# Expert layer on sorted tokens: rows sorted by expert through DRAM with GpSimd's indirect DMAs, one expert per tile

## The edit

The expert layer works on tokens sorted by expert. `sorted_rows` in DRAM has room for 4,096 rows of each expert (37,760 rows of 129 words: 128 channels and the token's number) and is first filled with rows that belong to nobody, 19.5 MB by one DMA that is issued during the first batch; GpSimd waits for it before the second. During the attention of batch b the norm, the gate, the argmax and the counting of places are done for batch b-1, and GpSimd writes its rows to their places by four indirect DMAs of 128 rows. After the last batch a table is worked out of which expert each of up to 39 tiles of 128 sorted rows belongs to. The tiles are fetched by 39 indirect DMAs with an index per row, and go in 10 groups of four through transpose, first layer, GELU, transpose and second layer. Each layer of a tile is one float32 matmul with the weights of its expert, whose number TensorE's sequencer loads into a register, and one small float32r matmul for the bias. The second norm follows, and 39 indirect DMAs write the rows to their tokens; rows of nobody fall outside the bounds and are dropped. Expert masks, picking, masked products and the halves of the expert weights are gone.

The core of the diff (not shown: tiles, semaphores, constants, ScalarE's copies and GELU of each group, the argmax, which is as before, the table of tiles, and the removed code):

```diff
+    TOKENS = B * S
+    WORK = TILES + E - 1
+    ROWS = E * TOKENS + WORK * P
+    ROW = C + 1
+    GROUPS = -(-WORK // NT)
+    FILL = 5
...
+            sp.wait_ge(fill_ready, 1)
+            sp.dma_start(sorted_rows.rearrange("(p r q) c -> p r (q c)", p=P, q=FILL),
+                         fill[:, :, :].rearrange("p q c -> p (q c)").unsqueeze(1).broadcast_to(
+                             [P, ROWS // (P * FILL), FILL * ROW])).then_inc(filled, 16)
...
+            sp.wait_ge(filled, 16)
+            sp.dma_start(w1_sb[:, :, :], W1).then_inc(w_loaded, 16)
+            sp.wait_ge(stored, 16 * WORK)
...
+                if not (isinstance(b, int) and b == 0):
+                    if p == 2:
+                        first_norm(b - 1, 0)
+                    if p == 6:
+                        send_rows(b - 1, (0, 1), 1)
+                    if p == 7:
+                        send_rows(b - 1, (2, 3), 2)
+            def first_norm(b, cell):
+                pool.wait_ge(aggr_ready, b + 1)
+                pool.tensor_tensor(rstd[:, :], aggr[:, :, 1], eps[:, :], ALU.add).then_inc(var1_ready, 1)
+                pool.tensor_tensor(negmean[:, :], zeros[:, :], aggr[:, :, 0], ALU.subtract).then_inc(mean1_ready, 1)
+                pool.wait_ge(var1_ready, b + 1)
+                pool.tensor_tensor(rstd[:, :], rstd[:, :], minus_half[:, :], ALU.pow).then_inc(rstd1_ready, 1)
+                pool.wait_ge(mean1_ready, b + 1)
+                pool.tensor_tensor(pool_carrier[:, 6:7], zeros[:, 0:1], zeros[:, 0:1], ALU.add)
+                wait_for(rstd1_ready, b + 1, 7)
+                for i in range(NT):
+                    pool.tensor_scalar(x1[:, i, 0:C], x1[:, i, 0:C], negmean[:, i:i + 1], rstd[:, i:i + 1], ALU.add, ALU.mult)
+                pool.tensor_copy(x1[:, :, C:ROW].bitcast(I32), ids[:, bass.ds(b * NT, NT)].unsqueeze(2)
+                                 ).then_inc(x1_ready, 1)
+            def send_rows(b, tiles, half):
+                wait_for(x1_ready, b + 1, 6 + 2 * half)
+                wait_for(place_ready, b + 1, 7 + 2 * half)
+                for i in tiles:
+                    pool.indirect_dma_start(sorted_rows[:, :], bass.IndirectOffsetOnAxis(place_int[:, i:i + 1], 0),
+                                            x1[:, i, :], None, bounds_check=ROWS - 1, oob_is_err=False
+                                            ).then_inc(rows_sent, 16)
...
+            for p in range(PAIRS):
+                step(0, p, before=p > 0, after=True)
+            pool.wait_ge(filled, 16)
+            with pool.Fori(1, B - 1) as b:
+                for p in range(PAIRS):
+                    step(b, p, before=True, after=True)
+            for p in range(PAIRS):
+                step(B - 1, p, before=True, after=p < PAIRS - 1)
+            first_norm(B - 1, 0)
+            send_rows(B - 1, (0, 1, 2, 3), 1)
...
+            def second_rstd(n):
+                tiles = group_of(n)
+                count = len(group_tiles(n))
+                pool.wait_ge(r_aggr, n + 1)
+                pool.tensor_tensor(rstd2[:, tiles], aggr2[:, tiles, 1], eps[:, 0:count], ALU.add).then_inc(var2_ready, 1)
+                pool.wait_ge(var2_ready, n + 1)
+                pool.tensor_tensor(rstd2[:, tiles], rstd2[:, tiles], minus_half[:, 0:count], ALU.pow
+                                   ).then_inc(rstd2_ready, 1)
+            def send_out(n):
+                pool.wait_ge(out_ready, n + 1)
+                for k in group_tiles(n):
+                    pool.indirect_dma_start(out, bass.IndirectOffsetOnAxis(xs[:, k, C:ROW].bitcast(U32), 0),
+                                            out_sb[:, k, :], None, bounds_check=TOKENS - 1, oob_is_err=False
+                                            ).then_inc(stored, 16)
+            def fetch_rows(n):
+                for k in group_tiles(n):
+                    pool.indirect_dma_start(xs[:, k, :], None, sorted_rows[:, :],
+                                            bass.IndirectOffsetOnAxis(row_i[:, k:k + 1], 0), bounds_check=ROWS - 1,
+                                            oob_is_err=False).then_inc(group_loaded[n], 16)
+            AHEAD = 4
+            pool.wait_ge(rows_known, 1)
+            pool.wait_ge(rows_sent, 16 * TILES)
+            for n in range(AHEAD):
+                fetch_rows(n)
+            for n in range(GROUPS):
+                second_rstd(n)
+                if n + AHEAD < GROUPS:
+                    fetch_rows(n + AHEAD)
+                if n > 0:
+                    send_out(n - 1)
+            send_out(GROUPS - 1)
...
+            def transpose_x1(b, t_no):
+                pe.wait_ge(x1_ready, b + 1)
+                for i in range(NT):
+                    last = pe.transpose(t_bank[t_no][:, i * P:(i + 1) * P], x1[:, i, 0:C], ident[:, :])
+                last.then_inc(x1T_psum, 1)
+            def gate_logits(b):
+                pe.wait_ge(x1T_copied, b + 1)
+                for i in range(NT):
+                    last = pe.matmul(logits_at[:, i, :], x1T[:, i * P:(i + 1) * P], wg_sb[:, :], start=True, stop=True)
+                last.then_inc(logits_psum, 1)
+            def count_places(b):
+                pe.wait_ge(chosen_ready, b + 1)
+                for i in range(NT):
+                    pe.matmul(place_at[:, i, :], ahead_of[:, :], chosen[:, i, :], start=True, stop=(i == 0))
+                    for j in range(i):
+                        pe.matmul(place_at[:, i, :], every[:, :], chosen[:, j, :], start=False, stop=(j == i - 1))
+                for i in range(NT):
+                    last = pe.matmul(total_at, every[:, :], chosen[:, i, :], start=(i == 0), stop=(i == NT - 1))
+                last.then_inc(place_psum, 1)
...
+                if has_values:
+                    pe.wait_ge(k_split, g + 2)
+                if not (isinstance(b, int) and b == 0):
+                    if p == 4:
+                        gate_logits(b - 1)
+                    if p == 5:
+                        count_places(b - 1)
                 pe.wait_ge(exp_ready, 8 * g + 4)
                 scores(par, 0, 1)
+                if not (isinstance(b, int) and b == 0):
+                    if p == 4:
+                        pe.wait_ge(argmax_step, 5 * (b - 1) + 1)
+                    if p == 5:
+                        pe.wait_ge(place_step, 4 * (b - 1) + 3)
...
+            transpose_x1(B - 1, 1)
+            gate_logits(B - 1)
+            count_places(B - 1)
+            def transposes_of(n, dst, src):
+                for i, k in enumerate(group_tiles(n)):
+                    last = pe.transpose(dst[:, i * P:(i + 1) * P], src(k), ident[:, :])
+                return last
+            def transpose_rows(n):
+                pe.wait_ge(group_loaded[n], 16 * len(group_tiles(n)))
+                if n >= 2:
+                    pe.wait_ge(xsT_copied, n - 1)
+                transposes_of(n, xsT_bank[n % 2], lambda k: xs[:, k, 0:C]).then_inc(xsT_psum, 1)
+            def layer_of(n, out_bank, a, w_sb, b_at):
+                for i, k in enumerate(group_tiles(n)):
+                    e = pe.value_load(expert_i[0:1, k:k + 1], min_val=0, max_val=E - 1)
+                    out_ap = out_bank[:, i * P:(i + 1) * P]
+                    pe.matmul(out_ap, two_ones[:, :], b_halves[:, bass.ds(e * (2 * P) + b_at, P)], start=True, stop=False)
+                    last = pe.matmul(out_ap, a[:, k, :], w_sb[:, bass.ds(e, 1), :].rearrange("p n c -> p (n c)"),
+                                     start=False, stop=True)
+                return last
+            def first_layer(n):
+                pe.wait_ge(xsT_copied, n + 1)
+                if n >= 2:
+                    pe.wait_ge(h_ready, n - 1)
+                layer_of(n, h_bank[n % 2], xsT, w1_sb, 0).then_inc(h_psum, 1)
+            def transpose_h(n):
+                pe.wait_ge(h_ready, n + 1)
+                if n >= 2:
+                    pe.wait_ge(hT_copied, n - 1)
+                transposes_of(n, hT_bank[n % 2], lambda k: h_sb[:, k, :]).then_inc(hT_psum, 1)
+            def second_layer(n):
+                pe.wait_ge(hT_copied, n + 1)
+                if n >= 2:
+                    pe.wait_ge(r_ready, n - 1)
+                layer_of(n, y_bank[n % 2], hT, w2_sb, P).then_inc(y2_psum, 1)
...
+            transpose_rows(0)
+            transpose_rows(1)
+            first_layer(0)
+            for n in range(GROUPS):
+                if n + 1 < GROUPS:
+                    first_layer(n + 1)
+                transpose_h(n)
+                if n + 2 < GROUPS:
+                    transpose_rows(n + 2)
+                second_layer(n)
...
+            def find_places(b):
+                dve.wait_ge(place_psum, b + 1)
+                dve.tensor_tensor(place[:, :, :], place_at, per_expert(next_row), ALU.add).then_inc(place_step, 1)
+                dve.wait_ge(place_step, 4 * b + 1)
+                dve.tensor_tensor(place[:, :, :], place[:, :, :], chosen[:, :, :], ALU.mult).then_inc(place_step, 1)
```

(148 more changed lines are left out.)

499 lines of the change are left out of this document (132 added, 367 removed).

## The program it belongs to

```python
def _L0_ffn_ref(x, Wg, bg, W1, b1, W2, b2):
    xf = x.reshape(-1, Hd)
    logits = xf @ Wg + bg
    gates = jax.nn.softmax(logits, axis=-1)
    idx = jnp.argmax(gates, axis=-1)
    h = jax.nn.gelu(jnp.einsum('th,ehi->tei', xf, W1) + b1, approximate=False)
    y = jnp.einsum('tei,eih->teh', h, W2) + b2
    out = jnp.take_along_axis(y, idx[:, None, None], axis=1)[:, 0, :]
    return out.reshape(B, S, Hd)
x = L0_attn_x
x = _layernorm(x + _L0_attn_ref(x, w_q, w_k, w_v, w_o), axis=-1)   # causal softmax attention
x = _layernorm(x + _L0_ffn_ref(x, Wg, bg, W1, b1, W2, b2), axis=-1)
```

## The kernel as it stood

| | |
|---|---|
| time, median of 3 runs | 944.53 us (944.47 to 948.74) |
| profiled execution, its own time | 947.65 us |
| its span | 945.7 us |
| TensorE busy | 864.9 us (91%), mean granted clock 0.963 |
| VectorE busy | 646.0 us (68%) |
| ScalarE busy | 571.8 us (60%) |
| GpSimd busy | 453.0 us (48%) |
| chain that ended last | TensorE 74%, VectorE 12%, issue 9%, ScalarE 2%, DMA 1%, GpSimd 1% |

### One profiled run, no edit

The page is one execution under the profiler, slowest core; times in us unless marked ns, Lnnn a source line. Parts: engine busy times, 40 slices in busy tenths (PEclk is TensorE's granted clock), DMA queues, the critical chain, the costliest instruction groups (busy, mean ns, idle before and its releaser), DMA issues.

```text
span 945.7 us, 18688 instructions
## 1 busy us (share of the span) xinstructions
PE 864.9 (91%) x5504; PEld 590.8 (62%) x5504; DVE 646.0 (68%) x2383; ACT 571.8 (60%) x1609; POOL 453.0 (48%) x880
## 2 busy tenths in 40 slices
PE   3998999989998999999899989999998589999895
PEld 2675766666676676666666766667665465566563
DVE  4676667747775777587657765775776446888875
ACT  4676667747774777577657765776686133333332
POOL 1566334433442444344334532443656346677764
PEclk8899999999999999999999999999999758999998
DMA  8100000000010000000000000001000000001001
GB/s 267 46 2 1 1 2 1 24 23 0 0 45 0 0 16 31 0 0 23 23 0 0 22 23 0 0 0 45 1 1 2 17 10 18 12 24 33 22 12 34
DMA packets 13344, 18.53 MB, mean 20 GB/s; under 512 B 1112, under 2 KB 6496, under 8 KB 13280
## 3 DMA queue, kind: packets, MB, share of 16 engines
q1 hardware_dynamic: 13280, 17.85, 5.7%
HBM read 7.36 MB, written 2.10 MB: 10 GB/s over the span
## 4 chain that ended last, share of the span: by engine, by line
PE 74%; DVE 12%; issue 9%; ACT 2%; DMA 1%; POOL 1%; DVEq 0%; SPq 0%; ACTq 0%; POOLq 0%
PE bank L478 15%; PE bank L471 15%; PE bank L486 12%; PE bank L443 7%; PE bank L444 6%; PE bank L445 6%; PE bank L635 4%; PE bank L636 3%; PE bank L637 3%; PE bank L655 3%; DVE bank L886 2%; DVE pT L900 1%; DVE negmax L886 1%; DMA wo_raw<-in_wo 1%; DVE o_lo L896 1%
## 5 line engine op out<-in xcount | busy, mean ns | idle before, releaser
L886 DVE CUSTOM_DVE_ANT_0 bank<-bank,mask 128x512 f32<-128x512 f32 (+3 forms) x512 | 244.2, 508 | 122.2 <-issue 122.1
L738 ACT ACTIVATE probs<-bank,negmax 128x512 f32<-128x512 f32 (+3 forms) x512 | 265.8, 527 | 57.0 <-DVE negmax L886 57.0
L351 POOL TENSOR_SCALAR probs<-probs,rsums 128x512 f32<-128x512 f32 (+3 forms) x512 | 264.2, 532 | 0.0
L345 POOL TENSOR_TENSOR pool_carrier<-zeros 128x1 f32<-128x1 f32 x192 | 37.0, 193 | 409.2 <-DVE rsums L892 409.2
L478 PE MATMUL bank<-ident,probs 128*128 128x128 f32 x1280 | 184.6, 282 | 22.4 <-DVE pT L900 20.7
L478 PEld LDWEIGHTS bank<-ident,probs 128*128 128x128 f32 x1280 | 143.6, 142 | 74.3 <-DVE pT L900 26.8
L900 DVE COPY pT<-bank 128x512 f32<-128x512 f32 (+1 forms) x192 | 123.9, 645 | 77.9 <-PE bank L478 77.9
L744 ACT ACTIVATE pT<-bank 128x512 f32<-128x512 f32 (+2 forms) x192 | 94.3, 491 | 98.8 <-PE bank L478 97.1
L486 PE MATMUL bank<-pT,v_sb 128*64 128x512 f32 (+3 forms) x1024 | 152.0, 439 | 0.6 <-ACT pT L744 0.5
L486 PEld LDWEIGHTS bank<-pT,v_sb 128*64 128x64 f32 x1024 | 68.2, 137 | 77.9 <-issue 59.6
L471 PE MATMUL bank<-k_hi,q_lo 64*128 64x512 f32 (+3 forms) x512 | 107.5, 417 | 0.3 <-ACT probs L738 0.3
(11 more groups left out here) (155 smaller groups left out, 1519.1 us busy)
## 6 DMA issues: line engine op xcount, KB each, us to landing
x_sb<-x_now SPq DMA_DIRECT2D x8, 256.0 KB, 2.3
out<-out_sb SPq DMA_DIRECT2D x8, 256.0 KB, 2.3
xT<-in_xT SPq DMA_DIRECT2D x1, 1792.0 KB, 10.9
x_now<-xT_hi SPq DMA_DIRECT2D x6, 256.0 KB, 2.3
x_now<-xT_lo SPq DMA_DIRECT2D x6, 256.0 KB, 2.4
x_next<-xT_hi SPq DMA_DIRECT2D x6, 256.0 KB, 2.3
x_next<-xT_lo SPq DMA_DIRECT2D x6, 256.0 KB, 2.8
w_raw<-in_W SPq DMA_DIRECT2D x2, 512.0 KB
```

What stands on the lines that cost most here:

```text
L351: pool.tensor_scalar(rows, rows, rsums[:, par, i, h:h + 1], 1.0, ALU.mult, ALU.mult).then_inc(normed, 1)
L738: act.activation(probs[:, par, h, rows_of(i)], s_bank[slot][h][:, 0:w], ACT.Exp, scale=-1.0, bias=negmax[:, par, i, h:h + 1], accum_out=su ...
L886: dve.tensor_tensor_reduce(out=s, in0=s, in1=mask[:, S - w:S], scale=-1.0, scalar=-MASKED, op0=ALU.add, op1=ALU.min, accum_out=negmax[:, p ...
```

## A guess before measuring

TensorE was taken to bound the attention, ending near 773 us, and GpSimd's indirect DMAs to order the stage behind: fetching from 799, 101 us of issues, 15 of norms, about 6 of drain, 921 us; range 872 to 980.

## Timing with the edit

Slower: a run takes 0.58% more time than it did.

The kernel takes 952.06 us (median of 18 runs) against 945.1 us before: a ratio of 1.0058, 95% interval 1.0041 to 1.0076. It is slower by 0.6%. The 0.6% rests on these 18 runs of each: beside the experiments the kernel before took 946.36 us (the first four) and 952.45 us (the last two) in the median, its runs lying between 942.5 us at a granted clock of 0.969 and 953.4 us at 0.956, so the experiments are read by their own times and stages rather than by ratios. The profiled execution's span is 951.7 us (945.7 us before).

The account below looks back on a forecast made before the run.

Parts of the forecast that it names:

- Work inside the attention: Attention, seven batches: 22 added TensorE instructions each, at most 6.2 us, put at 4.5 us a batch, 32 in all.
- The fill: First batch: filling 19.5 MB takes about 68 us at 287 GB/s and ends inside that batch, without a wait.
- The price of an indirect DMA: Stage after the attention: each of GpSimd's 39 fetches and 39 stores put at 1.3 us, 101 us together.
- two bounds: For an indirect DMA's price: a 0.53 us vector operation below and a 2.3 us landing above.
- The other way to a slow end: Last stage: 78 register loads stall TensorE's queue, 78 x 0.6 us more, about 968 us; slower overall had chance 0.28.
- The step that failed: Stage after the attention: GpSimd's indirect DMAs order it, 101 us of issues and 15 us of second norms.
- GpSimd's issues and norms: Last stage: 39 fetches and 39 stores at 1.3 us, 101 us; ten groups' second norms at 1.5 us, 15 us.
- The end: End of the kernel: about 6 us for the last group to drain, ending at 921 us.
- until the attention ends: Attention: with 32 us of added work it ends near 773 us, from about 741 us before.
- the way from the attention to the first fetch: After the attention: norm, gate, argmax, places, four sends and their landing, about 26 us, so fetching starts at 799.

Follow-up runs that it names:

- the first four: Against the changed kernel: bias split moved, 948.04 us; per-batch attention work left out, 913.52 us; last stage's bias matmuls left out, 932.73 us; fetches by SyncE, 941.45 us.
- the last two: Against the changed kernel: the 39 stores issued by SyncE, 933.59 us; 114 unused matmuls keeping TensorE busy up to the last stage, 949.17 us.

## Afterwards

### Why the prediction was wrong

The prediction was 921 us, faster by 2.5%; the kernel took 952.06 us, slower by 0.6%. In spans, the expert stage gave back 36.9 us (212.6 to 175.7 us behind the attention's last output) and the attention with its start grew by 42.9 us. **The main cause of the outcome is that the work moved into the attention costs 36 us there, which uses up what the shorter stage saves; and the stage saves no more than that because TensorE, which the forecast left out of it, sets its pace with 11.4 us for a group of four tiles, with GpSimd close to it at 11.8 us.** With the per-batch work left out of the attention for seven batches (the rest as it was), the attention's last output came 37.3 us earlier, and the kernel took 913.52 us (one run).

Point by point:

- **Work inside the attention: 32 us forecast, as TensorE's time for 22 more instructions in each of seven batches; near in size, by luck.** The seven batches grew by 36.9 us, from 621.1 to 658.0 us, and took 621.8 us with the work left out: it costs 36.2 us, 5.2 us a batch where 4.5 were forecast. But TensorE's instructions account for some 16 us of it (4.4 the transposes, 7.5 the gate, 4.2 the counting), half of the forecast. For 12.2 us, 1.75 us in every batch, TensorE stood still before its transposes until GpSimd had finished the norm, a wait for which the forecast had no term. And in four of the seven batches that step ran at a granted clock of 0.88 instead of 1.00 and took 13.8 us instead of 12.1 us, 7 us in all.
- **The start: forecast at nothing, it cost 5 to 6 us.** GpSimd splits the expert biases at the start, 2,048 elements on one partition, and while its subtraction ran for 4.55 us VectorE's `wk_lo` took 4.71 us instead of 0.42 us; the first projection began at 13.66 us instead of 7.82 us. With GpSimd told to wait until VectorE was done, `wk_lo` took 0.42 us again and the kernel 948.04 us, 1.0006 of the time before beside it (0.9977 to 1.0034) and 0.3% above the 945.1 us of the result: the start is what takes the outcome past half a per cent. The Trainium skill (SBUF — State Buffer, "SBUF: two separate sides") says that a VectorE operation with two SBUF inputs and a GpSimd operation that reads SBUF exclude each other: whichever starts first keeps the other out for the whole instruction. The trace agrees, 4.71 us beside 4.55 us, and in two runs where VectorE was first GpSimd took 5.4 to 5.5 us.
- **The fill: forecast as free, right.** 67.5 us from issue to landing against 68 us forecast, and the first step of the second batch took 17.2 us, 17.1 us before. It was near: the fill landed at 118.2 us, and the first batch's last output was rounded at 118.0 us.
- **The price of an indirect DMA: 1.3 us guessed between two bounds, right by luck.** 1.28 to 1.30 us from one to the next, 78 of them about 101 us. The other way to a slow end that the prediction named, the 78 register loads, did not come about: only 4.2 us of TensorE's idle time before its matmuls in the stage is put down to its own issuing, and without the bias matmuls, but with every load, the groups followed each other at 8.9 to 9.0 us at 1.2 GHz where GpSimd was not in the way. They are near, though: in that run, while the clock was back at 2.4 GHz for a few us, the tiles followed each other at 0.77 us, with 0.28 us of idle time for issuing before each.
- **The step that failed: the stage as GpSimd's chain alone.** The sum added GpSimd's issues and norms (116 us) and left TensorE out. GpSimd's own work was about that, 114 us, but it also waited 23.3 us for TensorE. TensorE waited for eight tiles to be fetched before its first layer, needed 17 us from there to the first group's result, and then 11.4 us per group: eight times 1.13 us for a tile and layer (0.40 us of it the bias matmul), eight transposes at 0.21 us, and gaps. This is its time at 1.2 GHz, and the forecast had no term for it. Taking 31 us of bias matmuls from TensorE shortened the stage by 15.6 us and left GpSimd as the limit; taking the 39 fetches, some 50 us, from GpSimd shortened it by 11.3 us, and taking the 39 stores by 13.8 us, at the end of the stage; both left the 11.37 us from group to group as they were. So TensorE paces the changed kernel's groups, and GpSimd is the next limit 0.4 us above; it orders the stage only before the first group and behind the last.
- **The clock: no term either.** It was 1.2 GHz from 787 us, when TensorE had begun to wait for norm, gate and places, to the end. Filling those waits with unused matmuls brought it into the stage at 2.4 GHz, but it was down again from 823 us and the stage took 172.7 us instead of 175.7 us: the stage's own instruction stream, busy 28 of 30 us by the records, did not hold the higher level. What it would take at 2.4 GHz no run shows.
- **The end: 6 us forecast for the last group to drain, 9.3 us measured behind GpSimd's last store**: 1.1 us until it landed, then 8 us of GpSimd's closing drain.

The sum again, in spans: 921 forecast; 11 more until the attention ends (6 in the first batch, most of it the start, and 5 in the seven others); 5 less for the way from the attention to the first fetch (21 us instead of 26); 23 more for GpSimd's waits for TensorE; 3 more at the end; 1 less of norms: 952.

What stays open is why the clock falls in some batches and not in others. The step in which the loop turns is longer (on average 14.5 us after, 13.5 us before) mostly by it: after, it took 12.8 to 12.9 us at a granted clock of 1.00 and 15.3 to 15.7 us at 0.78; before, 11.9 to 12.8 us at 1.00 and 14.2 to 14.3 us at 0.88.

### What to carry to other kernels

Work taken out of a stage and hidden in an earlier one is only hidden if that stage's bounding engine has room: here TensorE was 95% busy in the attention, and the work with its 22 small TensorE instructions cost 5.2 us per batch, less than half of it their own time. Look for the waits that such work brings: 1.75 us a batch went to one wait for another engine's norm. Before a new stage is priced by its most unusual engine, write down the time per group of each engine, at the clock the stage will have; with limits of 11.4 and 11.8 us, 31 us taken from the one bought 15.6 us here, and 50 us taken from the other 11 to 14 us, none of it between the groups; and the filling of the pipeline comes on top. And look at who runs at the start: a GpSimd operation on a single partition held VectorE up here for the 4.55 us that it ran.

### What the runs showed of the hardware

GpSimd's closing drain goes by the number of indirect DMAs in the program, not by when the last one was issued. All of them move 128 rows, so these runs don't tell the number of DMAs from the number of rows. The drain's record in the changed kernel (it begins at 936.3 us, while GpSimd still has stores to issue, and lasts 15.19 us):

```profile
L45 POOLq DRAIN  x1: 15187/15187/15187, 936.3 to 936.3; - x1
```

Time from GpSimd's last operation to the end of its drain:

| run | indirect DMAs | drain | per DMA |
|---|---|---|---|
| changed kernel, and the runs with the bias split moved, without bias matmuls, and with TensorE kept busy | 110 | 9.07 us | 0.082 us |
| per-batch work left out | 82 | 6.78 us | 0.083 us |
| fetches by SyncE | 71 | 5.88 us | 0.083 us |
| stores by SyncE | 71 | 5.90 us | 0.083 us |

In the kernel before, without such DMAs, the program closed 0.4 us after its last landing. So an indirect DMA here cost 1.3 us where it was issued and 0.08 us more at the end, even the 28 whose issue lay inside the attention.
